# Sorting 200,000 graph edges by groups of four columns, with 391 scatters a list in place of 1564

## The edit

Four columns (512 edges) are now placed together. VectorE builds, for each of the four columns, a one-hot of the edge's chunk (128 wide) and a copy of its words spread over 16 slots; TensorE adds up the four products, and a fifth matmul carries over the chunks that the group before left open. The result is up to 128 chunks of 16 slots, which ScalarE copies from PSUM, and one indirect DMA writes a chunk a partition: 391 scatters a list. The sorts of both lists now run one after the other ahead of any scatter, the destination list is dealt in a stage of its own, and the source list is dealt a group a quad inside the first layer's sum loop. The mean stage has no scatters left. GpSimd computes the edge weights that VectorE computed. A sorted row has five words by destination (four before) and 19 by source (as before). The order of rows in a table is now plain, so a load of the words of 4 tiles takes one piece of 20 or 76 bytes for each edge, where it took one of 64 or 304 bytes for four edges of a partition. The diff is cut to its core.

```diff
-WD = 4
-WS = 3 + ED
+CD, CS = 2 + BASES, 2 + ED
+WD, WS = CD + 1, CS + 1
 QE = HEADS * ED
 QW = D + QE + HEADS
-SC = 17
 CQ = EC // 4
+K = 16
+GC = 4
+DEALS = EC // GC
+RING = 4
+TRASH = RING * P
+BINS = 64
+ATTR = 17
...
-def scatter_pool(nc, pool, table, rows, words, staged, sent):
-    with pool.Fori(0, EC // (2 * SC)) as i:
-        for s in range(2):
-            pool.wait_ge(staged[s], i + 1)
-            pool.nop(nofuse=True)
-            for j in range(SC):
-                pool.indirect_dma_start(table, bass.IndirectOffsetOnAxis(ap=rows[:, s, j:j + 1], axis=0),
-                                        words[:, s, j, :], None).then_inc(sent[s], 16)
-    for s in range(2):
-        pool.wait_ge(sent[s], 16 * EC // 2)
...
+            ranks_src = ranks_of("src", edges)
+            words_src = sb("words_src", [P, EC, 2], F32, edges)
+            with ExitStack() as others:
+                ranks_dst = ranks_of("dst", others)
+                words_dst = sb("words_dst", [P, EC, CD], F32, others)
+                done_with = rank_phase(nc, x_in, src_in, dst_in, et_in, coeff_in, x, h, tmp, stat, ident, place, minus, before, blk_dst,
+                                       blk_src, eps, trash, ranks_dst, ranks_src, words_dst, words_src, h_tab, by_dst, by_src)
+                deal_phase(nc, ranks_dst, words_dst, place, trash, dealt_dst, done_with)
             with ExitStack() as sums0:
                 acc = sb("acc0", [P, NB, D + 1], F32, sums0)
-                sum_phase(nc, "l0", acc, D + 1, place, blk_dst, by_dst, WD, h_tab)
-                mean_phase(nc, acc, x, h, tmp, stat, ident, eps, wl_in, bl_in, wr_in, h_tab, edge, ea_in, by_src)
...
+                pool.wait_ge(et_loaded, 48)
+                pool.wait_ge(et_padded, 1)
+                for r in range(RELS):
+                    for b in range(BASES):
+                        w = words_dst[:, :, 2 + b]
+                        to = w if r == 0 else weighed[:]
+                        ins = nc.gpsimd.tensor_scalar(to, et_i, float(r), coeff[:, r, b:b + 1], ALU.is_equal, ALU.mult)
+                        if r == 0:
+                            ch.link(ins)
+                        else:
+                            ch.link(ins)
+                            ch.link(nc.gpsimd.tensor_tensor(w, w, weighed[:], ALU.add))
+                nc.gpsimd.memset(first_idx[:], 0).then_inc(weighing, 1)
...
+                sort(0, dst_i, words_dst[:, :, 1:2], 1.0, ranks_dst, blk_dst)
+                sort(1, src_i[:], words_src[:, :, 1:2], -1.0, ranks_src, blk_src)
...
+def tiles_of(table, count):
+    return table.rearrange("(g j p) w -> g p j w", j=count, p=P)
...
 def load_group(sp, table, words, g, ready):
-    rows = table.rearrange("(g r) w -> g (r w)", r=P * G)
-    sp.dma_start(words[:].rearrange("p j w -> p (j w)"),
-                 rows[bass.ds(g, 1), :].rearrange("a (p c) -> (a p) c", p=P)).then_inc(ready, 16)
+    sp.dma_start(words[:], tiles_of(table, G)[bass.ds(g, 1)].rearrange("a p j w -> (a p) j w")).then_inc(ready, 16)
...
+    def vector(self, dve, g, words):
+        nc, b, cols = self.nc, g % 2, slice(g * GC, (g + 1) * GC)
+        at = slice(g, g + 1)
+        iota = self.place[0:BINS, :]
+        if g >= 2:
+            dve.wait_ge(self.grouped, g - 1)
+        nc.vector.tensor_tensor(self.in_slot[b][:], self.place[:, 0:K].unsqueeze(1).to_broadcast([P, GC, K]),
+                                self.slot[:, cols].unsqueeze(2).to_broadcast([P, GC, K]), ALU.is_equal)
+        nc.vector.tensor_scalar(self.beyond[b][:], iota, self.opened[:, at], None, ALU.is_ge).then_inc(self.halfway, 1)
+        if g + 1 < DEALS:
+            nc.vector.tensor_scalar(self.left[b][:], iota, self.opened[:, at], None, ALU.is_equal)
+            nc.vector.tensor_scalar(self.next[b][:], iota, self.first[:, g + 1:g + 2], None, ALU.is_equal)
+        nc.vector.tensor_tensor(self.onehot[b], self.place[:].unsqueeze(1).to_broadcast([P, GC, P]),
+                                self.chunk[:, cols].unsqueeze(2).to_broadcast([P, GC, P]), ALU.is_equal)
+        dve.wait_ge(self.halfway, g + 1)
+        nc.vector.scalar_tensor_tensor(self.closed[b][:], iota, self.first[:, at], self.beyond[b][:], ALU.is_ge, ALU.subtract)
+        to = self.filled[b].rearrange("p c (k w) -> p c k w", k=K)
+        for lo, hi, of in words:
+            last = nc.vector.tensor_tensor(to[:, :, :, lo:hi], self.in_slot[b][:].unsqueeze(3).to_broadcast([P, GC, K, hi - lo]),
+                                           of.unsqueeze(2).to_broadcast([P, GC, K, hi - lo]), ALU.mult)
+        last.then_inc(self.spread, 1)
+    def tensor(self, pe, g):
+        nc, b, size = self.nc, g % 2, K * self.carried
+        pe.wait_ge(self.spread, g + 1)
+        if g + 1 < DEALS:
+            if g >= 2:
+                pe.wait_ge(self.move_kept, g - 1)
+            nc.tensor.matmul(self.moves[b][:, 0:P], self.left[b][:], self.next[b][:], start=True, stop=True).then_inc(self.moved, 1)
+        if g >= 2:
+            pe.wait_ge(self.copied, g - 1)
+        nc.tensor.matmul(self.sums[b][:, size:size + 1], self.closed[b][:], self.shift[:, g:g + 1], start=True, stop=True)
+        for c in range(GC):
+            last = nc.tensor.matmul(self.sums[b][:, 0:size], self.onehot[b][:, c, :], self.filled[b][:, c, :],
+                                    start=(c == 0), stop=(g == 0 and c == GC - 1))
+        if g:
+            pe.wait_ge(self.move_kept, g)
+            pe.wait_ge(self.copied, g)
+            last = nc.tensor.matmul(self.sums[b][:, 0:size].rearrange("p (k w) -> p k w", k=K), self.carry[1 - b],
+                                    self.out[(g - 1) % RING][:, :, 1:], start=False, stop=True)
+        last.then_inc(self.grouped, 1)
+    def scalar(self, act, g):
+        nc, b, r, size = self.nc, g % 2, g % RING, K * self.carried
+        if g + 1 < DEALS:
+            act.wait_ge(self.moved, g + 1)
+            if g >= 2:
+                act.wait_ge(self.grouped, g)
+            nc.scalar.activation(self.carry[b], self.moves[b][:, 0:P], ACT.Copy).then_inc(self.move_kept, 1)
+        act.wait_ge(self.grouped, g + 1)
+        if g >= RING:
+            act.wait_ge(self.sent[r], 16 * (g // RING))
+        dealt = self.sums[b][:, 0:size].rearrange("p (k w) -> p k w", k=K)
+        nc.scalar.activation(self.out[r][:, :, 1:], dealt, ACT.Copy)
+        nc.scalar.activation(self.out[r].bitcast(I32)[:, :, 0:1], dealt[:, :, 0:1], ACT.Copy)
+        nc.scalar.activation(self.rows[:, r:r + 1], self.sums[b][:, size:size + 1], ACT.Identity, bias=self.trash[:, r:r + 1]).then_inc(self.copied, 1)
+    def gpsimd(self, pool, g):
+        r = g % RING
+        pool.wait_ge(self.copied, g + 1)
+        pool.nop(nofuse=True)
+        pool.indirect_dma_start(self.table, bass.IndirectOffsetOnAxis(ap=self.rows[:, r:r + 1], axis=0),
+                                self.out[r].bitcast(I32).rearrange("p k w -> p (k w)"), None).then_inc(self.sent[r], 16)
...
+def deal_phase(nc, ranks, words, place, trash, table, done_with):
...
+                for g in range(DEALS):
+                    deal.gpsimd(pool, g)
+                deal.gpsimd_end(pool)
...
+def sum_deal_phase(nc, acc, place, blk, sorted_edges, table, ranks, words_src, ea_in, room, trash, dealt):
...
+            @block.gpsimd
+            def _(pool):
+                for q in range(QUADS):
+                    b = q % RING
+                    if q >= RING:
+                        pool.wait_ge(summed, pairs_of(q - RING))
+                    pool.wait_ge(words_ready[b], 16 * (q // RING + 1))
+                    pool.nop(nofuse=True)
+                    for j in range(H):
+                        pool.indirect_dma_start(rows[b][:, j, 0:D], None, table,
+                                                bass.IndirectOffsetOnAxis(ap=words[b][:, j, 0:1], axis=0)
+                                                ).then_inc(rows_ready[b], 16)
+                    if LAG <= q < DEALS + LAG:
+                        deal.gpsimd(pool, q - LAG)
+                deal.gpsimd_end(pool)
+            @block.scalar
+            def _(act):
+                for g in range(DEALS):
+                    deal.scalar(act, g)
+            @block.vector
+            def _(dve):
+                def one_hots(q):
+                    s = q % RING
+                    dve.wait_ge(words_ready[s], 16 * (q // RING + 1))
+                    one_hot(nc, onehot[s][:], place, words[s][:].bitcast(F32)[:, :, 2:3], H).then_inc(oh_ready, 1)
+                for b in range(RING):
+                    nc.vector.memset(rows[b][:, :, D:cols], 1.0)
+                nc.vector.memset(acc[:], 0.0).then_inc(cleared, 1)
+                for q in range(AHEAD):
+                    one_hots(q)
+                dve.wait_ge(cleared, 1)
+                for q in range(QUADS):
+                    if q + AHEAD < QUADS:
+                        one_hots(q + AHEAD)
+                    if q < DEALS:
```

(175 more changed lines are left out.)

336 lines of the change are left out of this document (139 added, 197 removed).

## The computation

```python
h = jnp.maximum(_layernorm(x), 0.0)      # x is 6250 x 128; so ahead of every layer
x = x + (segment_sum(h[src], dst) / jnp.maximum(count, 1.0)[:, None]) @ W_l.T + b_l + h @ W_r.T
...
# layer 1: for two bases b, segment_sum(coeff[edge_type][:, b] * h[src], dst), then matmuls
# layer 2: attention; q[src] . (k[dst] + edge_attr @ We), exp, weighted sums of v[dst] by src
# layer 3: segment_sum(h[dst], src)
```

## Baseline

| what | value |
|---|---|
| time, median of 3 | 15736.96 us (15730.9 to 15737.61) |
| the profiled execution | 15853.16 us, span 15851.3 us |
| GpSimd (POOL) busy | 9554.7 us, 60% of the span |
| TensorE (PE) busy | 5342.2 us, 34% |
| VectorE (DVE) busy | 5110.9 us, 32% |
| ScalarE (ACT) busy | 2948.8 us, 19% |
| mean granted TensorE clock | 0.604 of full speed |

### Its profile

How to read it: one execution, slowest core, us unless ns; L and a number is a source line. 1 busy time by engine, 2 the same in 40 slices (tenths; PEclk the granted TensorE clock), 3 DMA queues, 4 the chain that set the end, 5 groups by cost and what they waited for, 6 DMA issues and landing times. The chain is left out here.

```text
span 15851.3 us, 127777 instructions
## 1 busy us (share of the span) xinstructions
PE 5342.2 (34%) x26456; PEld 4326.3 (27%) x26457; DVE 5110.9 (32%) x13143; ACT 2948.8 (19%) x8860; POOL 9554.7 (60%) x9670
## 2 busy tenths in 40 slices
PE   3111102333331000005455555545555553333333
PEld 1000002233331000003333333445545453222322
DVE  5111102222221000004444444545555545222222
ACT  0000000000000000005555555323333331000000
POOL 3777776666666777765455455255555553666665
PEclk7555555555555555557767777777777776555555
DMA  1000001111111010001111111122222222222222
GB/s 63 10 2 2 2 2 37 46 46 46 46 46 23 13 21 13 13 16 41 41 41 41 41 41 41 28 85 80 79 81 80 81 78 57 51 50 51 51 51 55
DMA packets 649313, 668.90 MB, mean 42 GB/s; under 512 B 419156, under 2 KB 515576, under 8 KB 648360
## 3 DMA queue, kind: packets, MB, share of 16 engines
q0 software_dynamic: 335184, 555.05, 14.3%
q1 hardware_dynamic: 313944, 111.86, 3.1%
HBM read 609.46 MB, written 56.70 MB: 42 GB/s over the span
## 5 line engine op out<-in xcount | busy, mean ns | idle before, releaser
L523 POOL DMA_INDIRECT l_rows<-h_tab,l_words x3232 | 3099.6, 959 | 1879.7 <-issue 953.9
L565 PE MATMUL l_sums<-l_rows,l_onehot 128*128 128x129 f32 (+1 forms) x6464 | 1662.5, 438 | 3769.4 <-issue 2074.8
L565 PEld LDWEIGHTS l_sums<-l_rows,l_onehot 128*128 128x128 f32 x6464 | 1443.4, 328 | 3988.8 <-issue 2859.2
L756 POOL DMA_INDIRECT l_rows<-h_tab,l_words_d x1616 | 1527.6, 945 | 1525.4 <-ACT l_msg L784 1016.6
L1168 POOL DMA_INDIRECT l_kv<-kv_tab,l_words x1616 | 1555.6, 963 | 1304.9 <-DMA l_words<-by_src 605.0
L113 POOL DMA_INDIRECT by_dst<-words,rows x1564 | 1665.8, 1065 | 758.0 <-issue 521.3
L553 DVE TENSOR_TENSOR acc<-acc,l_sums 128x129 f32 (+1 forms) x3232 | 931.0, 288 | 3450.6 <-remote 1203.3
L113 POOL DMA_INDIRECT by_src<-l0n_words,l0n_rows x1564 | 1650.9, 1056 | 535.2 <-issue 519.8
L1297 PE MATMUL l_ps_q<-qtab,h 128*128 x3232 | 881.1, 432 | 1227.5 <-ACT h L1190 751.7
L874 PE MATMUL l_rank<-l_onehot_s,before 128*128 128x128 bf16 x1616 | 244.3, 306 | 2898.3 <-issue 1602.6
L900 PE MATMUL l_sums<-l_msg,l_onehot 128*128 128x256 f32 x3232 | 1188.4, 532 | 31.2 <-ACT l_msg L784 18.1
(11 more groups left out here) (225 smaller groups left out, 7442.2 us busy)
## 6 DMA issues: line engine op xcount, KB each, us to landing
l_rows<-h_tab,l_words POOLq DMA_INDIRECT x3232
l_words<-by_src SPq DMA_DIRECT2D x808, 38.0 KB
l_rows<-h_tab,l_words_d POOLq DMA_INDIRECT x1616
l_kv<-kv_tab,l_words POOLq DMA_INDIRECT x1616
by_dst<-words,rows POOLq DMA_INDIRECT x1564
by_src<-l0n_words,l0n_rows POOLq DMA_INDIRECT x1564
l_words_s<-by_src SPq DMA_DIRECT2D x202, 76.0 KB
by_src<-h SPq DMA_DIRECT2D x4, 3136.0 KB, 27.7
```

The costliest lines, as they stand in the source:

```text
L523: pool.indirect_dma_start(rows[b][:, j, 0:D], None, table, bass.IndirectOffsetOnAxis(ap=words[b][:, j, 0:1], axis=0)).then_inc(rows_ready[ ...
L565: done = nc.tensor.matmul(sums[b][:, j, 0:cols], onehot[b][:, j, :], rows[b][:, j, :], start=True, stop=True)
L756: pool.indirect_dma_start(rows[s][:, j, :], None, h_tab, bass.IndirectOffsetOnAxis(ap=words_d[s][:, j, 0:1], axis=0)).then_inc(rows_ready[ ...
```

## A guess before measuring

GpSimd's queue was taken to pace the kernel until the relation layer at about 7,060 us. Sorts 550, destinations 1,130, loop 4,600 and mean 300 make 6,580, 480 less; later layers add 200: 15,450 us, range 14,600 to 16,300.

## On the chip

Change in run time: -3.7%.

The changed kernel takes 15141.88 us (median of 4 runs, 15126.34 to 15186.19), the kernel before 15733.93 us beside it. The ratio is 0.9633, with a 95% interval of 0.9608 to 0.9658: 592 us less.

A forecast was written before the change was run, and what follows sets the result against it.

The forecast's parts named there:

- Scatters pace the kernel ahead of the relation layer: Up to about 7,060 us GpSimd's queue sets the pace; removing 1173 scatters a list removes most of 2,424 and 2,186 us.
- Two bare sorts with the norm: Ahead of any scatter, both sorts stand bare and take about 550 us with the norm.
- Dealing the destinations: Destination list's stage: eight small VectorE operations a group, 2.9 us with waits, times 391 groups is 1,130 us.
- The first layer's loop: Source dealing beside the first layer's sums runs serially: 11.7 us a quad, 4,600 us with the rest; sums alone took 2,450.
- Mean without scatters: The mean stage ahead of the relation layer, freed of its scatters, takes 300 us.
- Word loads in four times as many pieces: In the later layers these loads land later; GpSimd already waits 605.0 us on them in the attention layer; 200 us added.
- The strongest way to a slower kernel: First layer's loop: dealing waits for GpSimd's five transfers, 15 us a quad; kernel about 16,700 us; chance of slower 0.32.

## Afterwards

### Why the prediction was right in direction and too small

The time was forecast at 15,450 us, 287 less; it fell by 592, to 15141.88, inside the stated range but at twice the forecast gain.

**The main cause of the measured outcome** is that GpSimd's scatters no longer pace the destination list. In the kernel before, 1564 scatters at about 1.4 us each kept that list until 2,442 us; with two bare sorts (694 us) and 391 groups dealt (1,125 us) it is there at 1,819 us: 623 of the profiled 667 us. That it was the count of scatters is shown by thinning them to 460 a list in the kernel before, with nothing in their place: its destination stage ended at 1,074 us and its source stage took 757 us in place of 2,193. The source list gained only 52 us, because its dealing was put into the first layer's sum loop, where VectorE and TensorE wait for each other in turn: moving VectorE's dealing one group ahead, and nothing else, took the changed kernel from 15141.88 to 14087.41 us, and dealing the source list in a stage of its own to 14361.09.

Point by point:

- *Scatters pace the kernel ahead of the relation layer, which starts at about 7,060 us, and the change removes most of that.* Right; the layer's first gather starts at 7,075 us, which the window from 7,000 to 7,500 us that was named for it cannot show.
- *Two bare sorts with the norm, 550 us.* They took 694. Missed was that GpSimd, given the edge weights, holds up VectorE's one-hot writes of the first sort: 4608 ns each (median) against 629 with the weights on VectorE, where the first scatter started at 619 us in place of 700 and the kernel took 15077.2 us.
- *Dealing the destinations, 1,130 us, paced by VectorE at 2.9 us a group.* 1,125 us, but by another engine. TensorE is shown busy 1120.48 of these 1,125 us at a granted clock of 0.50, VectorE 782.73: seven operations and 2.0 us a group, where eight and 2.6 us were put. The number was right by luck, for the wrong engine.
- *The first layer's loop, in which the source list is dealt beside the sums, is serial: 11.7 us a quad (four tiles), 4,600 us.* The mechanism was right: with the loop's 391 scatters left out it took as long (its last gather started at 6,235 us, and at 6,237 with them). The size was 170 us too large (4,431 us, on average 11.1 us a quad), and that it came so near was in part luck. TensorE's five float products were put at one pass of about 1 us each, at the slow clock. The trace shows two passes for each, and all ten took 4.37 us in the quad that starts at 4002.40 us: the stage was granted 0.73 of full speed, and a pass took 406 to 849 ns. Ten passes at the 0.98 us that the scaling gave would have been nearly 10 us. VectorE's dealing took 3.06 us in that quad, where 3.5 were put.
- *Mean without scatters, 300 us.* It took 150; no row stood behind the 300.
- *Word loads in four times as many pieces cost the later layers 200 us.* **This is the step that failed.** It is the largest miss of the sum: with nothing put for it, the forecast gain would have been 480 us. From the relation layer's first gather to the end the kernel took 8,776 us before and 8,784 after: 8 us, with 1,104,440 packets on the hardware queue, which carries these loads, in place of 313,944. The step took a longer wait for a longer layer. GpSimd's gathers of the attention layer show that it was not (lines view, before and after):

```profile
L1168 POOL DMA_INDIRECT l_kv<-kv_tab,l_words x1616 | 1555.6, 963 | 1304.9 <-DMA l_words<-by_src 605.0 <-issue 495.6 <-DVE h L1269 204.3
```

```profile
L1367 POOL DMA_INDIRECT l_kv<-kv_tab,l_words x1616 | 1558.4, 964 | 1281.6 <-DMA l_words<-dealt_src 679.7 <-issue 473.3 <-DVE h L1468 128.6
```

The wait for words grew by 75 us, from 605.0 to 679.7, and the wait for VectorE's `h` shrank by 76; all idle time together fell. From its first gather to the last layer's first gather, this layer took 2,990 us before and 2,979 after. In the last layer the wait for words fell, from 475.9 to 348.9 us. The relation layer took 29 us more; why is open.
- *The strongest way to a slower kernel: VectorE's dealing waits for GpSimd's five transfers, 15 us a quad.* It did not happen. In that loop it was GpSimd that waited: a gather beside VectorE's dealing took 2.59 us, others 0.95, inside 2.92 us of slack.

The errors add up: 6,580 us were put for the way to the relation layer and 6,400 were needed (144 more for the sorts, 5 less for the destinations, 169 less for the loop, 150 less for the mean), and the 200 us for the later layers were 8. That is 372 us more gain than the sum's 280, and the kernel before reached the relation layer 15 us later than put: together the profiled 667 us, of which the timed medians show 592.

### What to carry to other kernels

Work put into a loop beside other work is hidden only if the order of instructions lets the engines run apart. Follow one round in a timeline before you count on it: if each engine's wait ends with the other's last instruction, the parts add up, and issuing one part a round ahead can be worth more than the whole change (1,054 us here against 592). And a wait that a change makes longer need not make its stage longer: sum the stage, not the wait.

### What the runs showed of the hardware

TensorE's clock did not follow the share in which it is shown busy. In the dealing of the destinations, with products of 64 columns, it is busy (by its matmuls' modelled ends) 1120.48 of 1,125 us and was granted 0.50 throughout, the 1.2 GHz level; in the source list's own stage, with products of 288 columns, it is busy 1173.25 of 1,216 us at 0.99, almost always the 2.4 GHz level. The weight load of 128 by 128 floats took 327 ns in the first and 190 ns in the second (lines view of each stage):

```profile
L633 PEld LDWEIGHTS dst_sums<-dst_filled,dst_onehot 128*128 128x128 f32 x3128 | 696.5, 327 | 5.9
```

```profile
L634 PEld LDWEIGHTS src_sums<-tmp 128*128 128x128 f32 x3128 | 563.1, 190 | 129.8
```

The Trainium skill (TensorE: Matmul & The Clock Gate, What's actually happening) says that the default state is throttled and that activity releases it. Here an engine with hardly a gap in its records stayed at the lower level for a whole stage, so its busy share alone did not foretell the clock.

Gathers that read one row over and over kept the DMA engines busier. With the source list's scatters left out of the changed kernel, its table was never written; taken as zeros, which no trace shows, it makes the last layer gather row 0 every time. Windows of 1,000 us in that layer, the changed kernel first, then that run:

```profile
13500.00:14500.00 1000.00, 344.53 (x1344) 299.26 (x1344) 287.49 (x836) 0.00 (x0) 647.85 (x674) 0.50 0.24 51
```

```profile
14000.00:15000.00 1000.00, 299.99 (x1174) 260.94 (x1173) 266.53 (x736) 0.00 (x0) 561.08 (x589) 0.50 0.92 45
```

The DMA engines' busy share is 0.92 where it was 0.24, with fewer bytes moved (45 GB/s against 51), and the layer took 2,799 us in place of 2,440. The kernel before with 70% of its scatters left out, so with part of the table unwritten, lies between: 0.39 at 52 GB/s in its last layer, from 10,800 to 11,800 us.
